# The last 15 tiles of an attention kernel: two banks of scores are made and exponentiated ahead of the third, and the last pair of score products goes behind one weighted sum

## The edit

In tiles k = 0 to 13, TensorE makes columns 512 to 1353 first (`order = (1, 2, 0)`) and columns 0 to 511 last; ScalarE takes their exponentials in the same order; the two waits on `exp_done` are swapped to match. TensorE now waits for both exponentials of the tile before ahead of the third piece, and for VectorE's product of two tiles before ahead of the first. Tile 14 keeps the old order. In step k = 0 `even_scores` stands behind the weighted sum and no longer in front of it.

```diff
+        def first_comes_last(h, i):
+            return after_tile(h, i) is None and (h, i) != (HEADS, TILES - 1)
...
# GpSimd
-                    pool.wait_ge(exp_done, parts_before(h) + 2 * t + 1)
+                    pool.wait_ge(exp_done, parts_before(h) + 2 * t + (2 if first_comes_last(h, t) else 1))
...
# ScalarE
+                    elif first_comes_last(h, i):
+                        rest = quiet_rest(h, i)[A]
+                        nc.scalar.activation(rest, rest, ACT.Exp, scale=SCALE).then_inc(exp_done, 1)
+                        act.wait_ge(shifted_ready, parts_before(h) + 2 * i + 2)
+                        nc.scalar.activation(probs[i][A, 0:BANK], t_ps[A, 0, :], ACT.Exp, scale=SCALE).then_inc(exp_done, 1)
+                        rest = None
...
# VectorE
-                dve.wait_ge(exp_done, parts_before(h) + 2 * (t + 1))
+                dve.wait_ge(exp_done, parts_before(h) + 2 * t + (1 if first_comes_last(h, t) else 2))
...
# TensorE, shifted_quiet
-                pe.wait_ge(exp_done, parts_before(h) + 2 * t - 1)
-                if k:
-                    pe.wait_ge(vec_probs, weighed_before(h) + t - 1)
-                if k == 1:
-                    pe.wait_ge(singles_maxed, len(MAXIMA))
+                banks = (t_ps[:, 0, :], rest[:, 0:BANK], rest[:, BANK:])
+                order = (1, 2, 0) if first_comes_last(h, t) else (0, 1, 2)
+                for c in order:
+                    if c == 0:
+                        pe.wait_ge(exp_done, parts_before(h) + 2 * t - (0 if k else 1))
+                    elif c == 1 and k == 0:
+                        pe.wait_ge(exp_done, parts_before(h) + 2 * t - 1)
+                    elif c == 1 or k == 0:
+                        pe.wait_ge(vec_probs, weighed_before(h) + t - 1)
+                    if c == 1 and k == 1:
+                        pe.wait_ge(singles_maxed, len(MAXIMA))
...
# TensorE, the loop over tiles
-                    if pairs and not ahead:
-                        even_scores(*pairs)
                     finish_sums((h - 1) * TILES + i - QUIET)
                     for tile in sums_beside(h, i):
                         weighted_sum(*tile)
...
-                    if pairs and ahead:
+                    if pairs:
                         even_scores(*pairs)
```

More of the change, by code:

```diff
@@ L834, in _ @@
                         rest = quiet_rest(h, i)[A]
-                        if (h, i) == (HEADS, TILES - 1):
+                        if not first_comes_last(h, i):
                             nc.scalar.activation(rest[:, 0:BANK], rest[:, 0:BANK], ACT.Exp, scale=SCALE).then_inc(side_ready, 1)
                             rest = rest[:, BANK:]
-                    nc.scalar.activation(rest, rest, ACT.Exp, scale=SCALE).then_inc(exp_done, 1)
+                    if rest is not None:
+                        nc.scalar.activation(rest, rest, ACT.Exp, scale=SCALE).then_inc(exp_done, 1)
                     whole_exp((h - 1) * TILES + i - QUIET)
@@ L1387, in shifted_quiet @@
                     pe.wait_ge(neg_max_placed[h % 2], placed_of(h))
-                pe.wait_ge(exp_done, parts_before(h) + 2 * t - 1)
-                if k:
-                    pe.wait_ge(vec_probs, weighed_before(h) + t - 1)
-                if k == 1:
-                    pe.wait_ge(singles_maxed, len(MAXIMA))
-                rest = quiet_rest(h, t)
-                for c, bank in enumerate((t_ps[:, 0, :], rest[:, 0:BANK], rest[:, BANK:])):
+                rest = quiet_rest(h, t)
+                banks = (t_ps[:, 0, :], rest[:, 0:BANK], rest[:, BANK:])
[9 more added lines that the diff above has]
+                        pe.wait_ge(singles_maxed, len(MAXIMA))
                     c0 = c * BANK
-                    if k == 0 and c == 2:
-                        pe.wait_ge(vec_probs, weighed_before(h) + t - 1)
                     w = min(BANK, N - c0)
@@ L1402, in shifted_quiet @@
                         rows = slice(g, g + SCORE_ROWS)
-                        ins = mm(bank[side:side + SCORE_ROWS, 0:w], k_ops[h % 3][rows, t::TILES][:, side:side + SCORE_ROWS], q_ops[h % 3][rows, c0:c0 + w],
-                                 start=True, stop=True)
+                        ins = mm(banks[c][side:side + SCORE_ROWS, 0:w], k_ops[h % 3][rows, t::TILES][:, side:side + SCORE_ROWS],
+                                 q_ops[h % 3][rows, c0:c0 + w], start=True, stop=True)
                     if c != 1:
```

## The program it belongs to

```python
# x (1354, 128); adj (1354, 1354), row-normalised
h = relu(layernorm(x)); x = x + graph_layer(h, adj, weight, bias)
h = relu(layernorm(x))
q = (h @ Wq.T).reshape(128, 1354, 8)     # 128 maps ("heads" in the kernel)
k = (h @ Wk.T).reshape(128, 1354, 8)
v = (h @ Wv.T).reshape(128, 1354, 8)
a = einsum("dnh,dmh->dnm", q, k) * 128 ** -0.5
a = softmax(a + adj + adj, axis=2)
out = einsum("dnm,dmh->dnh", a, v).reshape(1354, 1024)
return x + out @ Wo.T
```

## Baseline

| what | value |
| --- | --- |
| time, median of 3 runs | 399.31 us (lowest 399.24) |
| the profiled execution's own time | 399.61 us |
| its span, slowest core | 397.8 us |
| spans of the eight cores | 396.6 to 397.8 us |
| busy PE / DVE / ACT / POOL | 383.8 / 375.4 / 367.7 / 322.9 us |
| granted TensorE clock, mean | 0.995 to 1.0 |
| last 15 tiles, first scores to last weighted sum | 361.9 to 391.3 us |

### Profiler output for the unedited kernel

One profiled execution on the slowest core, in us unless ns is written; L12 is line 12 of the kernel. 1 busy time (PEld: TensorE's weight loads), 2 busy tenths in 40 slices (PEclk: granted clock), 3 DMA queues, 4 the chain that ended last, 5 costly groups with the idle time before them and its releaser, 6 DMA issues. The chain is left out here.

```text
span 397.8 us, 12167 instructions; the slowest of 8 cores (396.6 to 397.8 us)
## 1 busy us (share of the span) xinstructions
PE 383.8 (96%) x4558; PEld 201.0 (51%) x4558; DVE 375.4 (94%) x933; ACT 367.7 (92%) x626; POOL 322.9 (81%) x279
## 2 busy tenths in 40 slices
PE   7989989999999999999999999999999999999996
PEld 4665835554445454555454545555454444544333
DVE  8897999799999999999999999999999999999774
ACT  6968897699999999999999999999999999999882
POOL 5020465599999999999999999999999999998671
PEclk9999999899999999999999999999999999999999
DMA  7999437301110101010101020201020202020100
GB/s 183 261 353 325 127 87 162 92 20 31 23 33 19 32 23 34 18 40 12 38 15 42 10 47 8 48 5 47 5 45 7 50 3 50 2 54 4 37 6 5
DMA packets 25479, 23.92 MB, mean 60 GB/s; under 512 B 18735, under 2 KB 21977, under 8 KB 24910
## 3 DMA queue, kind: packets, MB, share of 16 engines
q1 hardware_dynamic: 25422, 23.16, 22.0%
HBM read 19.55 MB, written 3.51 MB: 58 GB/s over the span
## 5 line engine op out<-in xcount | busy, mean ns | idle before, releaser
L628 POOL TENSOR_TENSOR ring<-ring,adj_sb 124x698 f32<-124x698 f32 (+1 forms) x176 | 289.4, 1650 | 20.0 <-ACT ring L832 7.0
L827 ACT ACTIVATE ring<-t_ps 124x842 f32<-124x842 f32 x161 | 139.9, 869 | 0.2
L1432 PE MATMUL o_ps<-ring,v_sb 124*9 124x339 f32 (+4 forms) x1408 | 133.5, 450 | 1.4 <-DVE ring L1112 0.2
L1227 PE MATMUL s_ps<-k_ops,q_ops 63*64 63x422 f16 (+3 forms) x684 | 126.2, 438 | 1.3 <-DVE part_max L1086 1.2
L1077 DVE TENSOR_REDUCE part_max<-s_ps 128x1 f32<-128x510 f32 (+1 forms) x171 | 114.2, 668 | 2.0 <-PE s_ps L1227 1.8
L1378 PE MATMUL t_ps<-q_ops,k_ops 64*64 64x512 f16 (+1 forms) x804 | 103.4, 419 | 0.6 <-DMA q_ops<-neg_max 0.2
L1086 DVE CUSTOM_DVE_ANT_0 diff<-s_ps,diff 128x422 f32<-128x422 f32 (+1 forms) x171 | 101.4, 593 | 0.7 <-ACT diff L768 0.7
L768 ACT ACTIVATE diff<-s_ps 128x422 f32<-128x422 f32 (+1 forms) x171 | 90.2, 527 | 7.1 <-PE s_ps L1227 4.1
L1227 PEld LDWEIGHTS s_ps<-pair_ops,q_ops 63*64 63x64 f16 x342 | 31.6, 182 | 93.4 <-issue 83.9
L1227 PE MATMUL s_ps<-pair_ops,q_ops 63*64 63x422 f16 (+1 forms) x342 | 76.8, 446 | 0.2 <-ACT diff L768 0.2
L1227 PEld LDWEIGHTS s_ps<-k_ops,q_ops 63*64 63x64 f16 x684 | 61.0, 184 | 6.4 <-DVE part_max L1086 2.7
(11 more groups left out here) (221 smaller groups left out, 345.3 us busy)
## 6 DMA issues: line engine op xcount, KB each, us to landing
adj_sb<-in_adj_t SPq DMA_DIRECT2D x2, 2708.0 KB, 23.2
k_ops<-k_split SPq DMA_DIRECT2D x68, 42.3 KB, 1.9
q_ops<-q_split SPq DMA_DIRECT2D x32, 84.6 KB, 2.4
adj_sb<-in_adj_t SPq DMA_DIRECT2D x1, 2031.0 KB, 33.2
ring<-in_wqk SPq DMA_DIRECT2D x1, 1024.0 KB, 19.4
ring<-in_adj_mine SPq DMA_DIRECT2D x1, 1001.0 KB, 10.9
v_sb<-v_rows SPq DMA_DIRECT2D x17, 47.6 KB
o_cols<-o_sb SPq DMA_DIRECT2D x45, 11.9 KB
```

The costliest lines, as they stand in the source:

```text
L628: tt(probs[t][A, cols], probs[t][A, cols], adj[A, t, cols], ALU.mult).then_inc(pool_probs, 1)
L827: nc.scalar.activation(probs[i][A, 0:EDGES[2]], pair_ps[A, 0:EDGES[2]], ACT.Exp, scale=SCALE).then_inc(exp_done, 1)
L1227: ins = mm(out[side:side + SCORE_ROWS, :], keys[:, side:side + SCORE_ROWS], moving, start=True, stop=True)
L1432: ins = mm(o_ps[32 * c:32 * c + VROW, at:at + w], v_sb[b][0:ROWS, t * VROW:(t + 1) * VROW], probs[t][0:ROWS, c0:c0 + w], start=t == 0, sto ...
```

## Expected

TensorE was taken to bound most steps of the last 29 us, so only its idle time could be won: 0.4 + 0.2 + 0.2 - 0.25 = 0.55 us, giving 398.8 us, range 397.7 to 399.9.

## On the chip

Change in run time: +0.21%.

The changed kernel takes 400.05 us (median of 16 runs) against 399.32 us for the kernel before in the same sessions: ratio 1.0021, 95% interval 1.0013 to 1.0029. It is slower by about 0.8 us; 0.55 us faster was forecast, and 400.05 lies above the forecast's range.

The account below looks back on a forecast made before the run.

Parts of the forecast that it names:

- The loop of the last steps: Last five steps: pair first removes about 0.4 us, but a new single-bank loop takes 1.55 us a tile against 1.6; 0.2 us won.
- ScalarE's wait in the fourth step: Fourth step: scores wait 0.51 us for ScalarE's first exponential; VectorE gets its banks one exponential sooner, so 0.2 us is won.
- TensorE bounds the middle steps: Middle steps: TensorE works without idle time, repeating every 1.9 us, and no order of exponentials shortens them.
- The even scores: At the start: the weighted sum fills their 0.70 us wait for VectorE; next scores come earlier but meet VectorE's product; 0.4 us won.
- Tile 14: Near the end: it still begins with the first bank and waits for tile 13's late exponential; 0.2 to 0.3 us lost.
- The strongest way to the other side: Waits for the late first-bank exponential and GpSimd's 0.4 us later start cost 0.1 us in each of 14 steps: about 400.7 us.

## Looking back

### Why the prediction was wrong

Lengths here are of one stretch of the trace, from the first scores of tile 0 of the last 15 to the start of the last weighted sum. It took 28.57 us before and 29.38 us after, and the whole loss lies in it. "The pair" is the two banks with columns 512 to 1353, "the third piece" the scores of columns 0 to 511, made last in the new order.

**The main cause.** Exponentiating the pair first puts the first bank's exponential last, and there is only one such bank. TensorE's third piece waits for the exponential of the tile before, and since TensorE's rows keep the program's order, everything behind that piece starts later too, the scores that ScalarE needs next among them. In the changed kernel the third piece was given a second bank from tile 7 on; the later transposes had to move to another bank for it. The stretch fell from 29.38 to 28.21 us and the time from 400.05 to 399.00 us. The same edit in the kernel before left the stretch at 28.57 us. The new order alone, with the even scores in their old place, costs 1.08 us (29.65), which is more than the whole loss of 0.8.

The Trainium skill, page "Perfetto Trace Analysis", section "Optimizing Tensor Performance", has independent matmul groups rotate through different PSUM banks, so that one is emptied while the next is filled. The 1.17 us agree for the new order; in the old order the second bank gave 0.00 us, so here the advice pays only where the bank is the last thing waited for.

**The sum, term by term.** Forecast were 0.4 us won by the even scores, 0.2 by a shorter wait of TensorE for ScalarE in the fourth step, 0.2 in the last five steps, and 0.25 lost at tile 14. The even scores alone won 0.32 us. The new order alone lost 0.40 us up to tile 9, where 0.2 were to be won, and 0.68 us behind it, where 0.05 were to be lost. That makes 0.76 us lost, and 0.81 were measured.

**The loop of the last steps, 0.2 us forecast.** This is the step that failed with the largest share. The prediction named the new loop through the single bank and reckoned it at 1.55 us a tile against 1.6, without saying from which terms. The 1.6 was near: the five steps to tiles 10 to 14 took 8.23 us before, 1.65 each. In the changed kernel they took 9.05 us, 1.81 each, and the last two of them 4.08 us where the kernel before took 3.23. From tile 12's third piece to tile 14's scores the chain is 387.82 - 384.23 = 3.59 us over two tiles, about 1.8 each: third piece to transposes 0.42, transposes 0.39, weighted sum 0.76, the pair's scores to ScalarE 0.60, the pair's exponential 0.77, the first bank's 0.59, and 0.06 to TensorE. The prediction doesn't mention the transposes, which stand in TensorE's order inside the loop; even without them the chain is 3.20 us, 1.6 a tile, so there was next to nothing to win. With the old order put back in tiles 9 to 14 alone, 0.78 us of the loss were gone (29.38 to 28.60).

The gain that the prediction saw in the old loop is real, but only with the second bank: then the steps to tiles 10 to 14 took 7.66 us, 0.57 less than before. The end, from tile 14's scores to the last weighted sum, took back 0.32 us of it (3.38 against 3.06), since TensorE waited 0.66 us for GpSimd. Over the whole stretch the new order with the second bank (28.21 us) is no better than the old order with the even scores moved (28.25 us).

**ScalarE's wait in the fourth step, 0.2 us forecast.** It failed too. The scores of tile 5 did come early (1.35 us after tile 4's, not 1.81), but only two of their three pieces; the third waited for tile 4's exponential, and the next step took 2.49 us instead of 2.00. The two together are 0.02 us longer. The third piece starts 0.78 us after its pair, against 0.25 in tiles 6 and 7, which makes a wait of 0.53 us where it was 0.51. The wait moved behind two pieces and did not shrink.

**What is bound where.** The prediction said that TensorE bounds the middle steps, 1.9 us each, whatever the order. That was right for the steps to tiles 7 and 8, which changed by 0.01 us each. It was wrong for the step to tile 9, which grew by 0.24 us: tile 8's third piece waited for an exponential inside that full step (0.38 us after its pair), and with the second bank the step was 1.92 us again.

**The even scores, 0.4 us forecast.** Right in mechanism and near in size. Moved alone in the kernel before, they brought tile 1's scores 0.42 us nearer to tile 0's (2.44 to 2.02). The next step gave 0.16 us back and the step to tile 5 won 0.07, which leaves 0.32 us over the stretch (28.57 to 28.25). That kernel took 398.92 us, ratio 0.9989 (0.9979 to 0.9998).

**Tile 14, 0.25 us lost.** The visible wait is 0.63 us, but with that wait alone taken away (tile 14 in a bank of its own) only 0.15 us came back, and TensorE waited 0.76 us for GpSimd instead. The rest of the loss belongs to tile 13's late exponential, which delays both.

**The strongest way to the other side** was told as 0.1 us in each of 14 steps, 400.7 us, through the in-order wait and GpSimd's later start. The first mechanism is what the runs showed. GpSimd's shows as a wait of TensorE only where the wait for the bank is taken away (0.66 and 0.76 us). In size the order costs 1.08 / 14 = 0.08 us a step, but unevenly, with 0.68 us behind tile 9. The estimate for the loop that spoke against it had a margin of 0.05 us a tile and an error of 0.25.

**What stays open.** Up to tile 9 the order costs 0.40 us. The second bank gives back 0.23 of it; the rest lies in tiles 2 to 6, where that bank is still used by transposes, and a second bank there wasn't tried. Before, TensorE took 0.55 or 0.56 us from a tile's scores to the row behind them, in every tile from 1 on. In the changed kernel it took 0.65, 0.58, 0.71 and 0.66 us in tiles 1 to 4 and 1.20 in tile 5, and with the second bank 0.56 or 0.57 in tiles 8 to 12. So the third piece may be held up in tiles 1 to 4 too, which is not shown.

### What to carry to other kernels

When two consumers' pieces change places, price the buffer of the piece that becomes the last: if it is single, its consumer's whole tile now stands between two uses of it, and an in-order producer carries that wait into all that follows. Add up such a loop row by row, with everything that stands in the producer's program inside it and the latency from one engine to the next; a margin of a few hundredths of a microsecond a tile is no margin. And a long wait on a row is not its price: give that one tile its own buffer in thought and ask which engine is late next. Here a wait of 0.63 us was worth 0.15.

### What was not expected of the hardware

- A wait can be hidden in a merged row. In the kernel before, the six score matmuls of tiles 12 and 14 print 0.62 us each. In the changed one those of tile 12 print 0.97 us with no idle time before them, and only the row of the weight load, with 0.29 us of idle time, shows where TensorE stood.
- An early start can be worth nothing at all. Tile 5's scores began 0.46 us nearer to tile 4's, and one step later, at tile 6's scores, TensorE was 0.02 us behind where it would have been.
- At this size the traces are steadier than the times: the stretch agrees to 0.03 us over the eight cores, but for one core that waited for a DMA in one kernel, while the ratios have intervals of about 0.2%, or 0.8 us.
